# First chunk of a Mamba block: channel projections over four PSUM banks, gate projections moved into the first slots, their weights loaded into a buffer of later gates

## The chip, the cores and the metric

One core of one Trainium2 chip runs the whole program. The metric is device time in microseconds. The engines are named as in the profile: PE is TensorE, DVE is VectorE, ACT is ScalarE, POOL is GpSimd, SP is SyncE, which here only issues transfers. All data is float32.

## What is computed

The kernel computes two residual layers over 4 sequences of 1024 tokens with 512 features. The change touches only the first, a Mamba mixer with 1024 channels (8 blocks of 128, called units `e`), 16 states and a convolution of 4 taps:

```
proj = einsum('blh,he->bel', layernorm(x), W_in);  hidden, gate = split(proj)
hidden = silu(conv4(hidden) + conv_bias)
dt, B, C = split(hidden^T @ W_x);   dts = softplus(dt @ W_dt + b_dt)
state = exp(dts * A) * state + dts * B * hidden;   y = sum_n(state_n * C_n)
y = (y + hidden * D) * silu(gate);  x1 = x + layernorm(y^T @ W_out)
```

The second layer (a mixture of 32 experts with a shared one) follows in `tail` and is the same in both kernels.

## The kernel before

The mixer works through the 4096 tokens in 8 chunks of 512, two per sequence. The main loop of a chunk, called `now`, has 64 slots: 8 units `e` of 8 groups `g`, each group two of the 16 states. In a slot, ACT makes the decays of two states (L635) in a PSUM bank of `a_p`, POOL the input term (L453) in `h_buf`, DVE scans (L956), DVE or POOL multiplies with C (L967, L466), and PE sums over the states with an identity matrix (L810). `h_buf` is a ring of 8 slots: an input term waits until PE has summed the group eight before. Unit `e` starts on POOL with `input_of` (L443), which needs `dts` of that unit: PE projects dt (L797, `dt_of_unit` in slot 2), ACT makes the softplus (L614 to L619, slot 5), DVE adds (`finish_dt`, L946, slot 6).

Beside this, hand-written tables of slots place the work of the next chunk, called `ready`: layer norm and transposes (`LN1_*`), channel projection (`PROJECT`), last tap (`TAP`), convolution on DVE (`CONV`), gate projection (`GATE`), both Silus, the products with `W_x`. `done` is the chunk before, whose end is worked off. Every engine runs its own copy of the slots in order and waits on semaphores.

Before the first chunk's loop there is a prologue (`slot(None, Chunk(0, 0), None)`), in which nothing overlaps but the work of that one chunk. SP loads x, parameters and weights; `wp` and `wg` hold two packs each of channel and gate weights, and the pack after the next is loaded when a projection has ended. PE then does, for each of the 8 units, the channel projection into bank `hid_p` (`project`, L750) and the gate projection into bank `out_p` (`project_gate`, L763). ACT takes the last tap (L574) and three edge columns (L580) out of `hid_p`, DVE does the other taps (L930), ACT applies Silu to the channel (L586) and to the gate (L593), the latter into `gy[:, half]`. The next channel projection waits until the convolution has read `hid_p`:

```
pe.wait_ge(a_tap, ch.unit(e))
pe.wait_ge(v_conv, conv_all(ch, e - 1) if e else conv_count(ch, 0, 0))
```

After all units come the products with `W_x`: dt (`times_dt`, L774), whose first one waits for the last convolution (it writes `hid_p`), and B and C (`times_bc`, L787). ACT copies both out (L607, L601), SP stores B and C to HBM and reads them back, spread to all 128 partitions, in sixteen transfers of 512 KB (`spread`, L335), B and C of a group in turn.

In slot 0 of a chunk's loop SP issues the four loads of the next chunk's x (`load_x`, L315); DVE reads them in slots 1 and 2 (`ln1_stats`, L917), and ACT normalises in slots 4 and 5 (`ln1_norm`, L524 to L549). ACT keeps one set of function tables loaded; Silu lies in another set than Exp and Ln, so after a slot with a Silu the program loads the set for Exp and Ln by hand (L711, in the prologue L669); the compiler places every other load.

Of the kernel before, what the change touches and what calls it, by code (L numbers as in the profile page):

```python
# [12 lines left out]
P = 128  # L13
# [6 lines left out]
CH = 512  # L20
# [23 lines left out]
GATE = [35, 38, 42, 45, 49, 52, 56, 59]  # L44
SILU_GATE = [s + 4 for s in GATE]


# [10 lines left out]

OUT_PARTS = {3: (0, 3), 4: (3, 6), 5: (6, 8)}

# [75 lines left out]
def mixer(nc, ident, eps, x, wpack, w_x, wgate, params, w_dt, w_out, xe_d, x1_d, xf_d, xft_d, bc_d):  # L136

    with ExitStack() as ctx:
# [49 lines left out]
        s_w = [sem("wpack0_loaded"), sem("wpack1_loaded")]  # L188
        s_wg = [sem("wgate0_loaded"), sem("wgate1_loaded")]
        s_x = [sem(f"x_in{j}_loaded") for j in range(TT)]  # L190
        s_x1 = sem("x1_loaded")
# [57 lines left out]
        def first(ch):  # L249
            return isinstance(ch.pair, int) and ch.at(1) == 0  # L250

        def last(ch):
            return isinstance(ch.pair, int) and ch.at(1) == NCHUNK - 1

        def out_bank(ch, j):
# [35 lines left out]
        def _(sp):  # L291
# [68 lines left out]
            def slot(now, ready, done):  # L360
                if now is None and ready is not None:
                    for j in range(TT):
                        load_x(ready, j)
                    sp.dma_start(par[:], params).then_inc(s_par, 16)
                    for e in range(2):
                        load_pack(e, e, 0)
                        load_gate(ready, e)
                    sp.dma_start(wx_sb[:], w_x).then_inc(s_wx, 16)
                    sp.dma_start(wdt_sb[:], w_dt).then_inc(s_wdt, 16)
                    sp.dma_start(wout_sb[:], w_out).then_inc(s_const, 16)  # L370
                    for e in range(ET):
                        load_pack(e + 2, (e + 2) % ET, e + 1)
                        if e + 2 < ET:
                            load_gate(ready, e + 2)
                    store_bc(ready)
                    for g in range(NG):
                        spread(ready, g)
                    return
# [9 lines left out]
                for s in range(SLOTS):  # L388
                    if ready is not None:
                        if s == 0:  # L390
                            for j in range(TT):
                                load_x(ready, j)
                        for e in range(ET):
                            if s == PROJECT[e] + 3:
                                load_pack(now.unit(ET + e + 2), (e + 2) % ET, now.unit(ET + e + 1))
                            if s == (GATE[e - 2] + 3 if e > 1 else 28):
                                load_gate(ready, e)
                        if s == 60:
                            store_bc(ready)
                            for g in range(NG):  # L400
                                spread(ready, g)
                    if done is not None:
                        for j in range(TT):
                            if s == 8 * j + 8:
                                load_x1(done, j)
                            if s == 8 * j + 11:
                                store_x1(done, j)
                            if s == 8 * j + 15:
                                store_xf(done, j)
                            if s == 8 * j + 18:  # L410
                                store_xft(done, j)
# [93 lines left out]
        def _(act):  # L505
# [59 lines left out]
            def last_tap(ch, e):  # L565

                act.wait_ge(t_hid, ch.unit(e + 1))
                if not first(ch):
# [4 lines left out]
                at = TAPS - 1 if ch.half else 0  # L573
                ins = nc.scalar.activation(hs_of(ch, e)[:, at:], hid_p[:, at:], ACT.Identity,  # L574
                                           scale=par[:, e, TAPS - 1:TAPS], bias=par[:, e, TAPS:TAPS + 1])
                if ch.half == 0:
                    if e == 0:

                        act.wait_ge(v_conv, conv_count(ch, 0, 0))
                    ins = nc.scalar.activation(edge[:, e, :], hid_p[:, CH - TAPS + 1:CH], ACT.Identity,  # L580
                                               scale=par[:, e, 0:1], bias=par[:, e, TAPS:TAPS + 1])
# [6 lines left out]
            def silu_gate(ch, e):  # L588
                act.wait_ge(t_gp, ch.unit(e + 1))
                if e == 0:  # L590

                    act.wait_ge(t_out, ch.at(TT, -TT))
                nc.scalar.activation(gy[:, ch.half, e, :], out_p[:], ACT.Silu).then_inc(a_gs, 1)  # L593

# [64 lines left out]
            def slot(now, ready, done):  # L659
                if now is None and ready is not None:  # L660
# [4 lines left out]
                    for e in range(ET):  # L665
                        last_tap(ready, e)
                        silu_hidden(ready, e)
                        silu_gate(ready, e)
                    nc.scalar.preload_act_table_set(EXP_LN_SET)  # L669
# [10 lines left out]
                for s in range(SLOTS):  # L680
# [6 lines left out]
                    if done is not None:  # L687
                        for j in range(TT):
                            if s == 8 * j + 9:
                                finish_hat(done, j)  # L690
                            if s == 8 * j + 13:
                                finish_xf(done, j)
                            if s == 8 * j + 17:
                                xft_copy(done, j)
                    if ready is None:
                        continue
                    for j in range(TT):
# [25 lines left out]
        def _(pe):  # L723
# [16 lines left out]
            def project(ch, e, half):  # L740
                if half == 0:
# [4 lines left out]

                    pe.wait_ge(a_tap, ch.unit(e))
                    pe.wait_ge(v_conv, conv_all(ch, e - 1) if e else conv_count(ch, 0, 0))
                for k in range(half * KH // 2, (half + 1) * KH // 2):
                    mm = nc.tensor.matmul(hid_p[:], wp[:, e % 2, k * P:(k + 1) * P], xnt[:, k, :],  # L750
                                          start=(k == 0), stop=(k == KH - 1))
# [3 lines left out]
            def project_gate(ch, e, half):  # L755
                if half == 0:
                    pe.wait_ge(s_wg[e % 2], ch.at(16 * ET // 2, 16 * (e // 2 + 1)))
                    pe.wait_ge(a_gs, ch.unit(e))
                    if e == 0:

                        pe.wait_ge(v_c, ch.at(FIN, 5 * (TT - 1) + 3 - 2 * FIN))
                for k in range(half * KH // 2, (half + 1) * KH // 2):
                    mm = nc.tensor.matmul(out_p[:], wg[:, e % 2, k * P:(k + 1) * P],  # L763
                                          xnt[:, k, :], start=(k == 0), stop=(k == KH - 1))
# [88 lines left out]
            def slot(now, ready, done):  # L853
                if now is None and ready is not None:
                    for j in range(TT):
                        ln1_transpose(now, ready, j)
                    for e in range(ET):
                        for half in range(2):
                            project(ready, e, half)
                        for half in range(2):  # L860
                            project_gate(ready, e, half)
                    for e in range(ET):
# [16 lines left out]
                for s in range(SLOTS):  # L879
                    e, g = divmod(s, NG)  # L880
                    if e + 1 < ET and g == DT_OF_UNIT[0]:
                        dt_of_unit(now, ready, done, e)
                    if ready is not None:
                        for j in range(TT):
                            if s == LN1_TURN[j]:
                                ln1_transpose(now, ready, j)
                        for q in range(ET):
                            for half in range(2):
                                if s == PROJECT[q] + half:
                                    project(ready, q, half)  # L890
                                if s == GATE[q] + half:
                                    project_gate(ready, q, half)
                        for q in TIMES_DT.get(s, ()):
# [5 lines left out]
                    if done is not None:  # L899
                        if e < TT and g in OUT_PARTS:  # L900
                            project_out(done, e, OUT_PARTS[g])
                        if 1 <= e <= TT and g == 6:
                            xf_transpose(now, done, e - 1)
                    sum_states(now, e, g)
# [5 lines left out]
        def _(dve):  # L910
# [11 lines left out]
            def convolve(ch, e):  # L922
# [11 lines left out]
                if ch.half:  # L934
                    step(into[:, 0:TAPS - 1], hid_p[:, 0:TAPS - 1], TAPS - 1, edge[:, e, :])
                for s in range(1, TAPS):
                    step(into[:, s:], hid_p[:, 0:CH - s], TAPS - 1 - s, into[:, s:])
                if ch.half == 0:
                    for s in range(TAPS - 2, 0, -1):
                        step(edge[:, e, 0:s], hid_p[:, CH - s:CH], TAPS - 1 - s, edge[:, e, 0:s], s < TAPS - 2)  # L940
                assert made[0] == CONV_STEPS[ch.half]
# [53 lines left out]
            def slot(now, ready, done):  # L995
# [15 lines left out]
                for s in range(SLOTS):  # L1011
# [20 lines left out]
                    if done is not None:  # L1032
                        for j in range(TT):
                            if s == 8 * j + 7:
                                finish_stats(done, j)
                            if s == 8 * j + 10:
                                finish_add(done, j)
# [818 lines left out]
```

## Time and profile before

| what | before |
|---|---|
| median of 3 runs | 3041.68 us (3039.85 to 3045.01) |
| the profiled execution | 3043.11 us, span 3041.5 us, mean granted clock 0.95 |
| PE, POOL, DVE, ACT busy | 89%, 72%, 72%, 48% of the span |
| prologue, first chunk's loop | 0 to some 100 us, some 100 to 345 us |

A row of a timeline gives start, length, engine, line, operation, out<-in and, in brackets, how long the engine had been idle before and what ended that. Rows that follow each other are merged, so one row can stand for several instructions (xN). A matmul in float32 counts as two of PE's instructions. A row of the windows view gives the busy time of each engine in a stretch, the granted TensorE clock as a share of the full 2.4 GHz, and the transfer engines' share and rate.

### The profile page before, as it was taken

How to read it: one execution, taken by the hardware profiler on the slowest of the kernel's cores; microseconds unless marked ns; L12 is line 12 of the kernel's file. 1: busy time of each engine (PE TensorE's matmuls, PEld its weight loads, DVE VectorE, ACT ScalarE, POOL GpSimd, SP SyncE). 2: the span in 40 equal slices, each digit the busy share in tenths (PEclk: the TensorE clock that was granted, in tenths of full speed). 3: DMA queues.
4: the chain of work that ended last, by engine and by line, in shares of the span. 5: the costliest groups of instructions: out<-in, count | busy, mean ns of one | idle time of the engine just before them, and what ended most of it. 6: DMA issues, size and time to landing. Idle time of an engine off the chain costs nothing. (4 is left out here: it accounts for less than half of the span.)

```text
span 3041.5 us, 27992 instructions
## 1 busy us (share of the span) xinstructions
PE 2700.2 (89%) x6880; PEld 1244.5 (41%) x6880; DVE 2175.4 (72%) x2766; ACT 1458.0 (48%) x2543; POOL 2187.1 (72%) x1270
## 2 busy tenths in 40 slices
PE   7578988988988898898889889987779998999998
PEld 3233333333433333343333334333345555666443
DVE  2489888988878898897898889899624331222666
ACT  3346655755655575565556656655321111221433
POOL 0499988989988898998889999999704443000774
PEclk9799999999999999999999999998878999999999
DMA  3422501131140113114011311300044232887542
GB/s 117 156 100 80 198 25 52 32 133 45 49 141 25 52 32 133 47 47 141 32 46 32 132 56 42 122 31 25 4 188 177 98 115 91 272 270 241 180 128 84
DMA packets 130506, 301.81 MB, mean 99 GB/s; under 512 B 22849, under 2 KB 23105, under 8 KB 125857
## 3 DMA queue, kind: packets, MB, share of 16 engines
q1 hardware_dynamic: 96928, 243.61, 23.9%
q0 software_dynamic: 25088, 39.59, 3.8%
q10 hardware_dynamic: 8320, 16.78, 1.5%
q8 instruction: 54, 0.88, 0.1%
q14 instruction: 116, 0.94, 0.1%
HBM read 243.05 MB, written 101.19 MB: 113 GB/s over the span
## 5 line engine op out<-in xcount | busy, mean ns | idle before, releaser
L453 POOL TENSOR_TENSOR h_buf<-dtu,b_bc 128x1024 f32<-128x1024 f32 x512 | 1196.3, 2358 | 17.4 <-POOL dtu L443 7.7
L810 PE MATMUL y_p<-h_buf,ident 128*128 128x512 f32 x2048 | 1007.3, 625 | 97.6 <-POOL h_buf L466 93.4
L635 ACT ACTIVATE a_p<-dts,par 128x512 f32<-128x512 f32 x1024 | 662.9, 681 | 699.7 <-DVE h_buf L967 502.1
L810 PEld LDWEIGHTS y_p<-h_buf,ident 128*128 128x128 f32 x2048 | 398.7, 200 | 638.4 <-issue 453.9
L466 POOL TENSOR_TENSOR h_buf<-h_buf,c_bc 128x1024 f32<-128x1024 f32 x256 | 603.4, 2357 | 74.8 <-DVE h_buf L956 64.5
L956 DVE TENSOR_TENSOR_SCAN a_p<-a_p,state,h_buf 128x512 f32<-128x512 f32 x256 | 314.4, 1274 | 45.0 <-ACT a_p L635 36.8
L956 DVE TENSOR_TENSOR_SCAN h_buf<-a_p,state,h_buf 128x512 f32<-128x512 f32 x256 | 311.7, 1266 | 30.9 <-POOL h_buf L453 18.0
L956 DVE TENSOR_TENSOR_SCAN a_p<-a_p,h_buf 128x512 f32<-128x512 f32 x256 | 299.1, 1214 | 46.8 <-ACT a_p L635 41.5
L967 DVE TENSOR_TENSOR h_buf<-a_p,c_bc 128x1024 f32<-128x1024 f32 x256 | 311.7, 1217 | 3.3
L956 DVE TENSOR_TENSOR_SCAN h_buf<-a_p,h_buf 128x512 f32<-128x512 f32 x256 | 295.9, 1204 | 21.9 <-POOL h_buf L453 14.2
L750 PE MATMUL hid_p<-xnt,wp 128*128 128x512 f32 x512 | 255.1, 625 | 58.4 <-DVE edge L930 33.0
L1236 POOL DMA_INDIRECT xe_scratch<-xf_rows,route_slot x128 | 127.2, 994 | 190.0 <-DVE route_slot L1447 105.1
L763 PE MATMUL out_p<-xnt,wg 128*128 128x512 f32 x512 | 240.1, 594 | 4.1 <-ACT gy L593 3.8
L824 PE MATMUL out_p<-wout_sb,gy 128*128 128x512 f32 x448 | 209.7, 601 | 0.0
L1508 POOL DMA_DIRECT2D ye_scratch<-yo x32 | 23.0, 718 | 235.0 <-DVE yo L1593 220.0
L803 PE MATMUL y_p<-hs,skip 128*128 128x512 f32 x128 | 84.0, 742 | 120.5 <-DVE gy L973 120.4
L1683 POOL DMA_INDIRECT rows<-ye_scratch,route_slot x128 | 146.6, 1145 | 60.8 <-issue 54.2
L930 DVE SCALAR_TENSOR_TENSOR hs<-hid_p,par,hs 128x511 f32<-128x511 f32 (+2 forms) x192 | 143.3, 746 | 54.5 <-ACT edge L580 48.8
L443 POOL TENSOR_TENSOR dtu<-dts,hs 128x512 f32<-128x512 f32 x64 | 81.3, 1271 | 138.3 <-DMA b_bc<-bc_scratch 90.4
L750 PEld LDWEIGHTS hid_p<-xnt,wp 128*128 128x128 f32 x512 | 95.9, 195 | 203.1 <-issue 127.4
L763 PEld LDWEIGHTS out_p<-xnt,wg 128*128 128x128 f32 x512 | 96.1, 190 | 130.2 <-issue 130.2
L1585 DVE TENSOR_TENSOR hid<-bank_p,relu 128x512 f32<-128x512 f32 x32 | 22.1, 691 | 166.3 <-ACT relu L1567 166.3
(165 smaller groups left out, 3147.0 us busy)
## 6 DMA issues: line engine op xcount, KB each, us to landing
b_bc<-bc_scratch SPq DMA_DIRECT2D x64, 512.0 KB, 6.9
c_bc<-bc_scratch SPq DMA_DIRECT2D x64, 512.0 KB, 6.8
we<-in_wexp SPq DMA_DIRECT2D x32, 1024.0 KB, 7.1
wp<-in_wpack SPq DMA_DIRECT2D x66, 256.0 KB, 2.7
wg<-in_wgate SPq DMA_DIRECT2D x64, 256.0 KB, 2.7
xe_scratch<-xft ACTq DMA_DIRECT2D x8, 2048.0 KB, 7.5
xe<-xe_scratch SPq DMA_DIRECT2D x32, 512.0 KB, 4.0
ye_scratch<-yo POOLq DMA_DIRECT2D x32, 512.0 KB, 7.4
```

The source lines that it names most:

```text
L453: nc.gpsimd.tensor_tensor(h_buf[:, g % RING], dtu[:, e % 2, :].unsqueeze(1).to_broadcast((P, GN, CH)), b_bc[:, g * GN:(g + 1) * GN, :], AL ...
L466: nc.gpsimd.tensor_tensor(h_buf[:, g % RING], h_buf[:, g % RING], c_bc[:, g * GN:(g + 1) * GN, :], ALU.mult).then_inc(g_cp, 1)
L635: nc.scalar.activation(bank_of(g, k), dts[:, e % 2, :], ACT.Exp, scale=a_neg[:, e, n:n + 1]).then_inc(a_exp, 1)
L750: mm = nc.tensor.matmul(hid_p[:], wp[:, e % 2, k * P:(k + 1) * P], xnt[:, k, :], start=(k == 0), stop=(k == KH - 1))
L763: mm = nc.tensor.matmul(out_p[:], wg[:, e % 2, k * P:(k + 1) * P], xnt[:, k, :], start=(k == 0), stop=(k == KH - 1))
L810: mm = nc.tensor.matmul(y_p[:], ident[:], h_buf[:, g % RING, k, :], start=False, stop=(g == NG - 1 and k == GN - 1))
L824: mm = nc.tensor.matmul(out_bank(ch, j), gy[:, ch.half, k, j * P:(j + 1) * P], wout_sb[:, k, :], start=(k == 0), stop=(k == ET - 1))
L930: V.scalar_tensor_tensor(out, taken, par[:, e, tap:tap + 1], added, op0=ALU.mult, op1=ALU.add).then_inc(v_conv, 1)
L956: V.tensor_tensor_scan(h if g in POOL_GROUPS[e] else bank_of(g, k), bank_of(g, k), h, state[:, e, n:n + 1] if ch.half else 0.0, ALU.mult, ...
L967: V.tensor_tensor(h_buf[:, g % RING], a_p[:, (g % BANKS) * GN:(g % BANKS + 1) * GN, :], c_bc[:, g * GN:(g + 1) * GN, :], ALU.mult).then_in ...
L1236: nc.gpsimd.indirect_dma_start(xe_d, bass.IndirectOffsetOnAxis(ap=keep_slot[:, r * TT + j, k:k + 1].bitcast(U32), axis=0), xf[:, r % 2, j, ...
L1683: nc.gpsimd.indirect_dma_start(rows[:, k % RING_F, n, :], None, ye_d, bass.IndirectOffsetOnAxis(ap=keep_slot[:, order[k], n:n + 1].bitcast ...
```

## The change

In the first chunk alone the channel projections write the four banks of `a_p` in turn (these are free until the loop), so a projection waits for the convolution four units before. The gate projections leave the prologue: PE does all eight at slot 0 of the first chunk's loop, ahead of the sums, alternating between `out_p` and `hid_p`; ACT applies their Silu in slots 1 to 4, two in each, and loads the table for Exp and Ln by hand behind each pair. Their weights are no longer loaded through `wg`: eight loads go, behind the third channel pack reloaded, into `gy[:, 1]`, which is the place of the second chunk's gates. The Silu of a channel is issued one unit later on ACT. The four loads of the second chunk's x move from slot 0 to the end of the prologue's list on SP, ahead of the store of B and C. The transpose of the second chunk's first tile waits for all eight gate Silus, as it uses `hid_p`. Elsewhere formulas for slots were replaced by tables with the same values (`OUT`, `FIN_*`, `XF_*`), left out below.

```diff
+FIRST_GATE = [64] * ET
+FIRST_SILU_GATE = [65, 65, 66, 66, 67, 67, 68, 68]
...
+        def gate_slot(ch, q):
+            return FIRST_GATE[q] if first(ch) else GATE[q]
+        def silu_slot(ch, q):
+            return FIRST_SILU_GATE[q] if first(ch) else SILU_GATE[q]
+        def hid_bank(ch, e):
+            return a_p[:, e % (BANKS * GN), :] if first(ch) else hid_p[:]
+        def gate_bank(ch, e):
+            return hid_p[:] if first(ch) and e % 2 else out_p[:]
+        def gate_weights(ch, e):
+            return gy[:, 1, e, :] if first(ch) else wg[:, e % 2, :]
@@ SP, prologue @@
                     for e in range(2):
                         load_pack(e, e, 0)
-                        load_gate(ready, e)
...
                     for e in range(ET):
                         load_pack(e + 2, (e + 2) % ET, e + 1)
-                        if e + 2 < ET:
-                            load_gate(ready, e + 2)
+                        if e == 2:
+                            for q in range(ET):
+                                sp.dma_start(gate_weights(ready, q), wgate[q]).then_inc(s_first, 16)
+                    for j in range(TT):
+                        load_x(ready.next(), j)
                     store_bc(ready)
@@ SP, loop @@
-                        if s == 0:
+                        if s == 0 and not first(now):
                             for j in range(TT):
                                 load_x(ready, j)
@@ ACT, prologue @@
                     for e in range(ET):
                         last_tap(ready, e)
-                        silu_hidden(ready, e)
-                        silu_gate(ready, e)
+                        if e:
+                            silu_hidden(ready, e - 1)
+                    silu_hidden(ready, ET - 1)
@@ ACT, loop (behind decay and softplus, ahead of ln1_norm) @@
+                    own = [q for q in range(ET) if s + SLOTS == silu_slot(now, q)]
+                    for q in own:
+                        silu_gate(now, q)
...
-                    if s in SILU or s in SILU_GATE:
+                    if own or s in SILU or s in SILU_GATE:
                         nc.scalar.preload_act_table_set(EXP_LN_SET)
@@ PE, ln1_transpose @@
                 if j == 0:
                     pe.wait_ge(a_dt, ch.at(1, 0))
+                    if now is not None and first(now):
+                        pe.wait_ge(a_gs, ET)
@@ PE, project @@
-                    pe.wait_ge(a_tap, ch.unit(e))
-                    pe.wait_ge(v_conv, conv_all(ch, e - 1) if e else conv_count(ch, 0, 0))
+                    if first(ch):
+                        if e >= BANKS * GN:
+                            pe.wait_ge(a_tap, e - BANKS * GN + 1)
+                            pe.wait_ge(v_conv, conv_all(ch, e - BANKS * GN))
+                    else:
+                        pe.wait_ge(a_tap, ch.unit(e))
+                        pe.wait_ge(v_conv, conv_all(ch, e - 1) if e else conv_count(ch, 0, 0))
@@ PE, project_gate @@
-                    pe.wait_ge(s_wg[e % 2], ch.at(16 * ET // 2, 16 * (e // 2 + 1)))
-                    pe.wait_ge(a_gs, ch.unit(e))
+                    if first(ch):
+                        pe.wait_ge(s_first, 16 * ET)
+                    else:
+                        pe.wait_ge(s_wg[e % 2], ch.at(16 * ET // 2, 16 * (e // 2 + 1 - ET // 2)))
+                    if not first(ch):
+                        pe.wait_ge(a_gs, ch.unit(e))
+                    elif e >= 2:
+                        pe.wait_ge(a_gs, e - 1)
+                    elif e == 1:
+                        pe.wait_ge(a_dt, 1)
@@ PE, prologue @@
                         for half in range(2):
                             project(ready, e, half)
-                        for half in range(2):
-                            project_gate(ready, e, half)
@@ PE, loop (ahead of the sums) @@
+                    for q in range(ET):
+                        for half in range(2):
+                            if s + SLOTS == gate_slot(now, q):
+                                project_gate(now, q, half)
```

## Rows read from the trace of the kernel before

**Rows 1.** Windows view, prologue, unit 0, unit 1, units 3 to 7.
```profile
core 0: us, PE busy (x) PEld busy (x) DVE busy (x) ACT busy (x) POOL busy (x), PEclk, DMA share, GB/s
18.60:81.20 62.60, 58.54 (x128) 24.30 (x128) 20.72 (x40) 17.34 (x32) 0.00 (x0) 1.00 0.22 59
...
100.60:148.40 47.80, 16.28 (x30) 6.82 (x31) 23.82 (x30) 18.20 (x36) 29.82 (x17) 0.68 0.60 230
148.40:178.50 30.10, 23.04 (x54) 9.57 (x52) 27.01 (x29) 16.35 (x26) 29.68 (x17) 0.89 0.19 71
...
208.65:340.00 131.35, 119.59 (x263) 49.34 (x264) 120.25 (x137) 81.01 (x116) 127.52 (x74) 0.97 0.27 92
```

**Rows 2.** Timeline of PE, end of prologue's rounds and start of unit 0.
```profile
23.88 3.60 PE L763 MATMUL out_p<-xnt,wg 128*128 128x512 f32 x8
27.98 3.67 PE L750 MATMUL hid_p<-xnt,wp 128*128 128x512 f32 x8 [0.50 <-DVE edge L930]
...
81.24 7.11 PE L774 MATMUL hid_p<-hs,wx_sb 128*128 128x512 f32 x16 [0.50 <-DVE edge L930]
88.27 7.05 PE L787 MATMUL misc_p<-hs,wx_sb 128*32 128x512 f32 x16
...
96.97 1.02 PE L803 MATMUL y_p<-hs,skip 128*128 128x512 f32 x2
113.07 5.97 PE L810 MATMUL y_p<-h_buf,ident 128*128 128x512 f32 x8 [15.07 <-POOL h_buf L466]
```

**Rows 3.** Timeline of DVE in unit 0.
```profile
110.42 1.22 DVE L967 TENSOR_TENSOR h_buf<-a_p,c_bc 128x1024 f32<-128x1024 f32 x1
127.07 0.69 DVE L917 BATCH_NORM_STATS2 st<-x_in 128x6 f32<-128x512 f32 x1 [15.44 <-DMA x_in<-in_x]
```

**Rows 4.** Timelines of ACT and of POOL in unit 0.
```profile
100.52 2.52 ACT L635 ACTIVATE a_p<-dts,par 128x512 f32<-128x512 f32 x4 [0.76 <-DVE dts L946]
...
137.01 1.30 ACT L635 ACTIVATE a_p<-dts,par 128x512 f32<-128x512 f32 x2 [2.01 <-DVE h_buf L967]
...
140.72 0.19 ACT L524 ACTIVATE neg_in<-mv_in 128x2 f32<-128x2 f32 x1
...
141.88 1.52 ACT L549 ACTIVATE x_in<-x_in,shift_in,rstd_in 128x512 f32<-128x512 f32 x2
...
148.42 1.27 POOL L443 TENSOR_TENSOR dtu<-dts,hs 128x512 f32<-128x512 f32 x1 [1.58 <-DVE dts L946]
```

**Rows 5.** Groups by form of PE, prologue: count, busy us, mean ns, idle before.
```profile
L763 PE MATMUL out_p<-xnt,wg 128*128 128x512 f32 x64 | 28.8, 592 | 0.0
```

**Rows 6.** Timeline of SP's queue, first pack reloaded.
```profile
24.08 0.33 SPq L295 DMA_DIRECT2D wp<-in_wpack  x1
```

**Rows 7.** Timelines of ACT and DVE, last round of the prologue.
```profile
77.34 0.78 ACT L574 ACTIVATE hs<-hid_p,par 128x512 f32<-128x512 f32 x1 [2.71 <-PE hid_p L750]
...
78.40 2.31 DVE L930 SCALAR_TENSOR_TENSOR hs<-hid_p,par,hs 128x511 f32<-128x511 f32 x3 [4.91 <-ACT edge L580]
80.63 0.46 DVE L930 SCALAR_TENSOR_TENSOR edge<-hid_p,par,edge 128x2 f32<-128x2 f32 x2
```

**Rows 8.** Transfer issues at 24 us: KB each, us from issue to landing.
```profile
wp<-in_wpack SPq DMA_DIRECT2D x1, 256.0 KB, 2.6
```

**Rows 9.** Windows view, first loads.
```profile
4.00:6.00 2.00, 0.00 (x0) 0.00 (x0) 0.00 (x0) 0.00 (x0) 0.00 (x0) 1.00 1.03 274
...
8.00:10.00 2.00, 0.00 (x0) 0.00 (x0) 1.79 (x6) 0.81 (x5) 2.00 (x7) 1.00 1.06 405
```

**Rows 10.** Windows view, where the granted clock falls and rises again.
```profile
100.50:101.00 0.50, 0.00 (x0) 0.00 (x0) 0.00 (x0) 0.48 (x1) 0.43 (x1) 0.60 0.74 197
...
117.50:118.00 0.50, 0.50 (x2) 0.28 (x1) 0.00 (x0) 0.00 (x0) 0.12 (x1) 0.83 1.04 418
```

**Rows 11.** Timeline of ACT, a table load behind Silus and the decays after it.
```profile
298.53 1.28 ACT L711 ACT_TABLE_LOAD   x1
299.82 2.52 ACT L635 ACTIVATE a_p<-dts,par 128x512 f32<-128x512 f32 x4
```

**Rows 12.** The page's first part, PE: busy us, share, instructions.
```profile
PE 2700.2 (89%) x6880; PEld 1244.5 (41%) x6880; DVE 2175.4 (72%) x2766; ACT 1458.0 (48%) x2543; POOL 2187.1 (72%) x1270
```

More of the change, by code:

```diff
@@ L56 @@
 DT_OF_UNIT = (2, 5, 6, 7)
-OUT_PARTS = {3: (0, 3), 4: (3, 6), 5: (6, 8)}
+OUT_PARTS = ((0, 3), (3, 6), (6, 8))
+OUT = [[8 * j + 3, 8 * j + 4, 8 * j + 5] for j in range(4)]
+FIN_STATS = [7, 15, 23, 31]
+FIN_HAT = [9, 17, 25, 33]
+FIN_ADD = [10, 18, 26, 34]
+FIN_XF = [13, 21, 29, 37]
+XF_TURN = [14, 22, 30, 38]
+XF_COPY = [17, 25, 33, 41]
 EARLY = 4
@@ L189, in mixer @@
         s_wg = [sem("wgate0_loaded"), sem("wgate1_loaded")]
+        s_first = sem("first_gates_loaded")
         s_x = [sem(f"x_in{j}_loaded") for j in range(TT)]
@@ L395, in slot @@
                                 load_pack(now.unit(ET + e + 2), (e + 2) % ET, now.unit(ET + e + 1))
-                            if s == (GATE[e - 2] + 3 if e > 1 else 28):
+                            if s == (min(GATE[e - 2] + 3, 59) if e > 1 else 28):
                                 load_gate(ready, e)
@@ L403, in slot @@
                         for j in range(TT):
-                            if s == 8 * j + 8:
+                            if s == FIN_ADD[j] - 2:
                                 load_x1(done, j)
-                            if s == 8 * j + 11:
+                            if s == FIN_ADD[j] + 1:
                                 store_x1(done, j)
-                            if s == 8 * j + 15:
+                            if s == FIN_XF[j] + 2:
                                 store_xf(done, j)
-                            if s == 8 * j + 18:
+                            if s == XF_COPY[j] + 1:
                                 store_xft(done, j)
@@ L573, in last_tap @@
                 at = TAPS - 1 if ch.half else 0
-                ins = nc.scalar.activation(hs_of(ch, e)[:, at:], hid_p[:, at:], ACT.Identity,
+                ins = nc.scalar.activation(hs_of(ch, e)[:, at:], hid_bank(ch, e)[:, at:], ACT.Identity,
                                            scale=par[:, e, TAPS - 1:TAPS], bias=par[:, e, TAPS:TAPS + 1])
@@ L579, in last_tap @@
                         act.wait_ge(v_conv, conv_count(ch, 0, 0))
-                    ins = nc.scalar.activation(edge[:, e, :], hid_p[:, CH - TAPS + 1:CH], ACT.Identity,
+                    ins = nc.scalar.activation(edge[:, e, :], hid_bank(ch, e)[:, CH - TAPS + 1:CH], ACT.Identity,
                                                scale=par[:, e, 0:1], bias=par[:, e, TAPS:TAPS + 1])
@@ L592, in silu_gate @@
                     act.wait_ge(t_out, ch.at(TT, -TT))
-                nc.scalar.activation(gy[:, ch.half, e, :], out_p[:], ACT.Silu).then_inc(a_gs, 1)
+                nc.scalar.activation(gy[:, ch.half, e, :], gate_bank(ch, e), ACT.Silu).then_inc(a_gs, 1)
             def bc_copy(ch):
@@ L688, in slot @@
                         for j in range(TT):
-                            if s == 8 * j + 9:
+                            if s == FIN_HAT[j]:
                                 finish_hat(done, j)
-                            if s == 8 * j + 13:
+                            if s == FIN_XF[j]:
                                 finish_xf(done, j)
-                            if s == 8 * j + 17:
+                            if s == XF_COPY[j]:
                                 xft_copy(done, j)
+                    own = [q for q in range(ET) if s + SLOTS == silu_slot(now, q)]
+                    for q in own:
+                        silu_gate(now, q)
                     if ready is None:
+                        if own:
+                            nc.scalar.preload_act_table_set(EXP_LN_SET)
                         continue
@@ L745, in project @@
                         pe.wait_ge(a_xnt, ch.tile(TT))
-                    pe.wait_ge(a_tap, ch.unit(e))
-                    pe.wait_ge(v_conv, conv_all(ch, e - 1) if e else conv_count(ch, 0, 0))
+                    if first(ch):
[5 more added lines that the diff above has]
+                        pe.wait_ge(v_conv, conv_all(ch, e - 1) if e else conv_count(ch, 0, 0))
                 for k in range(half * KH // 2, (half + 1) * KH // 2):
-                    mm = nc.tensor.matmul(hid_p[:], wp[:, e % 2, k * P:(k + 1) * P], xnt[:, k, :],
+                    mm = nc.tensor.matmul(hid_bank(ch, e), wp[:, e % 2, k * P:(k + 1) * P], xnt[:, k, :],
                                           start=(k == 0), stop=(k == KH - 1))
@@ L762, in project_gate @@
                 for k in range(half * KH // 2, (half + 1) * KH // 2):
-                    mm = nc.tensor.matmul(out_p[:], wg[:, e % 2, k * P:(k + 1) * P],
+                    mm = nc.tensor.matmul(gate_bank(ch, e), gate_weights(ch, e)[:, k * P:(k + 1) * P],
                                           xnt[:, k, :], start=(k == 0), stop=(k == KH - 1))
@@ L882, in slot @@
                         dt_of_unit(now, ready, done, e)
+                    for q in range(ET):
+                        for half in range(2):
+                            if s + SLOTS == gate_slot(now, q):
+                                project_gate(now, q, half)
+                            if ready is not None and s == GATE[q] + (half if GATE[q] < SLOTS - 1 else 0):
+                                project_gate(ready, q, half)
                     if ready is not None:
@@ L890, in slot @@
                                     project(ready, q, half)
-                                if s == GATE[q] + half:
-                                    project_gate(ready, q, half)
                         for q in TIMES_DT.get(s, ()):
@@ L899, in slot @@
                     if done is not None:
[L900 to L903, printed above, removed]
+                        for j in range(TT):
+                            for part, at in zip(OUT_PARTS, OUT[j]):
+                                if s == at:
+                                    project_out(done, j, part)
+                            if s == XF_TURN[j]:
+                                xf_transpose(now, done, j)
                     sum_states(now, e, g)
@@ L934, in convolve @@
                 if ch.half:
-                    step(into[:, 0:TAPS - 1], hid_p[:, 0:TAPS - 1], TAPS - 1, edge[:, e, :])
+                    step(into[:, 0:TAPS - 1], hid_bank(ch, e)[:, 0:TAPS - 1], TAPS - 1, edge[:, e, :])
                 for s in range(1, TAPS):
-                    step(into[:, s:], hid_p[:, 0:CH - s], TAPS - 1 - s, into[:, s:])
+                    step(into[:, s:], hid_bank(ch, e)[:, 0:CH - s], TAPS - 1 - s, into[:, s:])
                 if ch.half == 0:
                     for s in range(TAPS - 2, 0, -1):
-                        step(edge[:, e, 0:s], hid_p[:, CH - s:CH], TAPS - 1 - s, edge[:, e, 0:s], s < TAPS - 2)
+                        step(edge[:, e, 0:s], hid_bank(ch, e)[:, CH - s:CH], TAPS - 1 - s, edge[:, e, 0:s], s < TAPS - 2)
                 assert made[0] == CONV_STEPS[ch.half]
@@ L1033, in slot @@
                         for j in range(TT):
-                            if s == 8 * j + 7:
+                            if s == FIN_STATS[j]:
                                 finish_stats(done, j)
-                            if s == 8 * j + 10:
+                            if s == FIN_ADD[j]:
                                 finish_add(done, j)
```

## The prediction

> **What bounds the kernel now.** I read the table of stages first [rows 1]. Before 100.6 us only TensorE has long work: from 18.6 to 81.2 it is busy 58.5 of 62.6 us, VectorE 20.7, ScalarE 17.3, GpSimd nothing. From 148.4 on the first chunk's loop belongs to GpSimd, 29.68 of 30.10 us in unit 1 and 127.5 of 131.35 us from unit 3 to the chunk's end. Between the two lies unit 0 (100.6 to 148.4), where nobody is full: TensorE 16.3 of 47.8 us, GpSimd 29.8. So two stretches can give time: the prologue, and the idle part of unit 0. What follows 148.4 is a chain of data without a clock of its own; a start moved by some us moves the end by as much.
>
> Next the timeline of TensorE in the prologue [rows 2]. Eight rounds stand in series: channel projection, gate projection, then a wait of 0.5 us on VectorE's last step on `edge`. The gate projection hides most of tap and convolution of the same unit, because both use `hid_p` alone. After round eight come the products with W_x, 81.24 to 95.32. I call that end T.
>
> Last, unit 0 in the timelines of VectorE, ScalarE and GpSimd. VectorE stands 15.44 us until the second chunk's x lands at 127.07 [rows 3], since these four loads are queued on SP behind the sixteen spreads. Then ScalarE works through slots 4 to 7, and GpSimd's `input_of` of unit 1 starts at 148.42 [rows 4], T + 53.1. From there GpSimd is full. My two numbers are thus how far T moves, and what becomes of the 53.1.
>
> **The prologue.** A projection of eight matmuls takes 3.60 us of which the last is 0.592 [rows 2, 5]; seven starts in 3.01, so one projection behind the other costs 8 x 0.43 = 3.44. The first is done at 24.08, when SP issues the next pack [rows 6]. With four banks nothing else holds the second to eighth: tap to end of convolution is 77.34 to 81.09, 3.75 us, of which VectorE has 2.7 [rows 7], below 3.44 a unit. Seven more end at 24.08 + 24.1 = 48.2, if the weights are there.
>
> They are, but for one. A pack is issued when the projection two before it ends and lands 2.6 us later [rows 8], within 3.44. But behind pack 4 (issued 31.0, landed 33.6) SP now queues all eight gate packs, 2.1 MB, and pack 5 stands behind them, with 2.36 MB to move in all. At the 405 GB/s of 8 to 10 us [rows 9], which holds packs of this shape, that ends at 39.4; projection 4 ends at 37.8. Stall 1.6 us. Ends: none, and 4.4 at the 274 GB/s of 4 to 6 us [rows 9]; a gain is excluded, as a pack can't be early. Packs 6 and 7 are in time again.
>
> So projection 7 ends at 49.8, its convolution 3.75 later at 53.5, and the W_x products start at 53.7 instead of 81.24: 27.6 us earlier. Their wait for the last convolution was left as it was, though they write a bank that is now free, so TensorE idles 3.8 us there. After work ended at 97.99 the granted clock fell to half between 100.5 and 101.0; after work resumed at 113.07 it came back between 117.5 and 118.0, some 4.6 us on [rows 2, 10]. I charge 4.6 us at the lower level, 1.2 GHz, which loses 2.3. Ends: nothing, and 7.0, if the first sixteen products all ran low. T moves by 27.6 - 2.3 = 25.3.
>
> Free items. The two gate packs that no longer load early stood behind both channel packs. The eight issues on SP, 0.33 each [rows 6], take 2.7 together, less than their data. GpSimd's own queue keeps its order. The four x loads stand ahead of the store of B and C and the spreads, but go out at about 50, some 20 us before that store. Gate weights land by 40, needed at 72. From chunk 1 on the new tables name the same slots as the formulas before: nothing.
>
> **Unit 0.** Times from here are after T. Decays of slots 0 and 1 end at 7.7 as before (100.52 + 2.52) [rows 4]. TensorE starts the gates at 1.65, where the skip term of unit 0 started [rows 2]; gates 0 and 1 end at 5.1 and 8.6. Gate q waits for the Silu of q - 2. On ScalarE every slot from 1 to 4 now holds a load of Silu's table, two Silus of 0.58, and a load back. A load is 1.28 and what follows starts 0.01 after it [rows 11]. Slot 1: 7.7 + 1.28 + 1.16 + 1.28 = 11.4. Slot 2: its decay needs the scan of slot 0, done by 11.4, and takes 1.3 to 12.7; Silu 2 follows at 14.6; gate 3 ends at 16.6 (gates 2 on run back to back from 9.6, when the first Silu frees its bank), Silu 3 and the load reach 18.4. Slot 3: the decay waits for the C product of slot 1, done at 16.3 [rows 3], so no wait; gates 4 and 5 end at 20.1 and 23.6; 25.5. Slot 4: gates 6 and 7 end at 27.1 and 30.6, Silu 7 at 31.2.
>
> In slot 4 the first LN1 pair comes before the hand-written load. It takes 1.16 + 1.52 us [rows 4], and its Ln and Exp find Silu's table. Which set the compiler then picks no row shows: between no further load and two (one for Ln alone, one for Exp). I take two, 2.6 us, as the code asks for each function by itself. Slot 4 ends at 31.2 + 2.7 + 2.6 + 1.3 = 37.8. The Trainium skill, "ScalarE activation tables: per-element evaluation and per-set limits", section "Table sets in the compiler and the runtime", says the back end picks in each block the set serving the longest run; by that one set would serve both, and the sum would be 1.3 us better. No row here shows it.
>
> From the decay of slot 5 to `input_of` of unit 1 the order is as before: 137.01 to 148.42, 11.4 us [rows 4]. TensorE has dt of unit 1 ready at 35.8 (gate 7 at 30.6, skip term, two sums, dt), before ScalarE asks at 39. So `input_of` starts at 49.2 to 49.4 instead of 53.1: 3.7 gained. Behind the new waits stand, on ScalarE, the decays of slots 2 to 5 and so VectorE's scans; on TensorE the sums of slots 0 to 4, needed only when GpSimd's ring of eight comes round in unit 1. The 15.44 us on x are gone, but Silus and table loads fill most of that room: they are what is late next.
>
> **Sum.** 27.6 - 2.3 + 3.7 = 29.0. The profiled execution took 3043.11 (span 3041.5), so 3014.1; it stands 1.4 above the median of the three runs, 3041.68, hence **3012.7**.
>
> **Rivals.** (a) *A table switch costs more than its record*: if ScalarE also empties itself, a switch is about twice 1.28. The same walk with 2.56 in each place ends slots 1 to 3 at 14.0, 21.6 and 29.1, Silu 7 at 34.1 and slot 4 at 44.5 rather than 37.8, since TensorE's pace no longer hides it: gain 22.3, time 3019.4. For: ten more switches on the chain. Against: the decay starts 0.01 us after a load [rows 11]. The Trainium skill, "ScalarE: Activation LUTs", section "What ACT_TABLE_LOAD costs", gives 1283 ns plus a drain of about 1380, 2.66 in all; by it the time would be some 3020, and the trace agrees with the first part alone.
> (b) *The gates stand in series with unit 0* (slower): TensorE heads its queue with eight gates, each pair waiting on a ScalarE that switches tables, and if unit 0 has no room for this, 8 x 3.44 + 10 x 1.28 = 40.3 us are added against 25.3 saved: +15.0, 3056.7. It decides once `input_of` of unit 1 starts later than T + 78.4. For: TensorE is the busiest engine of the whole span, 89% [rows 12]. Against: it is idle 31.5 of 47.8 us just there [rows 1].
> (c) *The shift is lost later*: the loop meets something that doesn't move with it, time as before, 3041.7. Against: GpSimd is full from unit 1 on and waits for data alone [rows 1].
>
> **Numbers.** Forecast 0.78, (a) 0.12, (b) 0.06, (c) 0.04. The forecast's bounds: best, no stall, clock kept, no extra loads: 1.6 + 2.3 + 2.6 more, 3006; worst, stall 4.4 and some more time at the low clock, 3017 to 3020. With (a) and a scatter of runs of 3039.85 to 3045.01 the range is 3005 to 3022. About 0.2%, 6 us, is what a measurement can tell from no change: faster 0.90, same 0.04, slower 0.06.
>
> **What would show it.** W_x products from about 54; one gap of 1 to 4 us before projection 5, none before others; a clock at half after 53; gates in one row at T + 1.65 to T + 31; eight to ten table loads in slots 1 to 4; no wait of VectorE on x; `input_of` of unit 1 some 49 after T and at about 119; the same pace from there. It is wrong if T comes later than 73, or if the 49 is over 60.

## The result

The changed kernel takes 3012.74 us in the median of 4 runs (3009.42 to 3018.05), the kernel before 3043.35 in 4 runs; the ratio is 0.9898, 95% interval 0.9874 to 0.9922. Executions of one kernel lie up to 13 us apart (3030.09 to 3043.48 in experiment 1), so small differences are read here from places within a trace, not from times alone. The profiled execution of the changed kernel took 3018.05, 25.1 less than the one of before (3043.11).

TensorE's timeline of the changed kernel, prologue and start of unit 0:

```profile
18.56 20.30 PE L790 MATMUL a_p<-xnt,wp 128*128 128x512 f32 x40 [0.77 <-ACT xnt L589]
41.96 11.99 PE L790 MATMUL a_p<-xnt,wp 128*128 128x512 f32 x24 [3.10 <-DMA wp<-in_wpack]
57.89 8.80 PE L822 MATMUL hid_p<-hs,wx_sb 128*128 128x512 f32 x16 [3.94 <-DVE edge L982]
66.62 7.05 PE L835 MATMUL misc_p<-hs,wx_sb 128*32 128x512 f32 x16
...
75.32 3.60 PE L811 MATMUL out_p<-xnt,gy 128*128 128x512 f32 x8
...
83.44 3.67 PE L811 MATMUL out_p<-xnt,gy 128*128 128x512 f32 x8 [1.09 <-ACT gy L620]
...
100.68 3.60 PE L811 MATMUL hid_p<-xnt,gy 128*128 128x512 f32 x8
104.12 1.02 PE L851 MATMUL y_p<-hs,skip 128*128 128x512 f32 x2
...
108.41 1.02 PE L845 MATMUL misc_p<-dt_t,wdt_sb 128*128 128x512 f32 x2
```

The first five projections (40 matmuls) run without a gap. Then TensorE waits 3.10 us for pack 5, and 3.94 us for the last convolution. T, the end of the products with W_x, is 66.62 + 7.05 = 73.67 instead of 95.32 [rows 2]. The eight gates stand in one row behind it, with one wait of 1.09 for the first Silu, and end at T + 30.6; dt of unit 1 is projected at T + 34.7.

The timelines of ScalarE (slots 1 and 4) and GpSimd in unit 0:

```profile
81.41 1.28 ACT L620 ACT_TABLE_LOAD   x1
82.70 0.60 ACT L620 ACTIVATE gy<-out_p 128x512 f32<-128x512 f32 x1
83.19 0.59 ACT L620 ACTIVATE gy<-hid_p 128x512 f32<-128x512 f32 x1
83.80 1.28 ACT L744 ACT_TABLE_LOAD   x1
85.10 1.38 ACT L662 ACTIVATE a_p<-dts,par 128x512 f32<-128x512 f32 x2
...
105.02 1.28 ACT L552 ACT_TABLE_LOAD   x1
106.32 0.30 ACT L552 ACTIVATE rstd_in<-mv_in,eps 128x2 f32<-128x2 f32 x1
106.63 1.28 ACT L554 ACT_TABLE_LOAD   x1
...
110.21 1.28 ACT L744 ACT_TABLE_LOAD   x1
111.51 1.30 ACT L662 ACTIVATE a_p<-dts,par 128x512 f32<-128x512 f32 x2
...
122.92 1.27 POOL L470 TENSOR_TENSOR dtu<-dts,hs 128x512 f32<-128x512 f32 x1 [5.54 <-DVE dts L998]
```

Ln (L552) and Exp (L554) each got a load of its own. The load by hand that closes slot 4 ends at 111.5, T + 37.8, and `input_of` of unit 1 starts at 122.92, T + 49.25, where it was T + 53.1 [rows 4]. VectorE reads x at 90.92 without a wait (15.44 us before [rows 3]). From there the pace is the old one: in the windows view (columns as in [rows 1]) GpSimd is busy 29.71 of 30.12 us in unit 1 and 127.48 of 130.88 from unit 3 on.

```profile
122.90:153.02 30.12, 22.49 (x52) 9.79 (x50) 27.05 (x30) 16.27 (x26) 29.71 (x18) 0.89 0.19 71
...
183.12:314.00 130.88, 119.26 (x263) 49.50 (x264) 120.36 (x137) 81.02 (x116) 127.48 (x75) 0.97 0.27 93
```

From `input_of` of unit 1 to the end of the span it is 2893.1 us before (3041.5 - 148.42) and 2893.5 after. So the whole gain stands by then: 25.50 us at that place, 21.65 of them from T and 3.85 from unit 0.

### The profile page after: what moved, and what is told of

Same layout as the page of the kernel before. It is cut to its first block and busy times, and to the rows that moved or that the text cites. A ratio compares the mean times of both kernels' runs of the same rounds, so it can differ in the third digit from the quotient of the medians.

```text
span 3016.4 us, 28007 instructions
## 1 busy us (share of the span) xinstructions
PE 2700.8 (90%) x6880; PEld 1246.7 (41%) x6880; DVE 2174.0 (72%) x2766; ACT 1470.8 (49%) x2553; POOL 2189.9 (73%) x1270
## 5 line engine op out<-in xcount | busy, mean ns | idle before, releaser
L790 PE MATMUL hid_p<-xnt,wp 128*128 128x512 f32 x448 | 222.8, 621 | 55.8 <-DVE edge L982 29.3
L811 PE MATMUL out_p<-xnt,wg 128*128 128x512 f32 x448 | 211.3, 594 | 4.1 <-ACT gy L620 3.8
L790 PEld LDWEIGHTS hid_p<-xnt,wp 128*128 128x128 f32 x448 | 83.5, 194 | 181.2 <-issue 105.6
L1324 PE MATMUL bank_p<-xfc,sup 128*128 128x512 f32 x256 | 135.0, 691 | 5.4 <-DMA sdown<-in_sdown_t 5.4
L872 PEld LDWEIGHTS out_p<-wout_sb,gy 128*128 128x128 f32 x448 | 87.5, 196 | 110.3 <-issue 110.3
```

The source lines that it names most:

```text
L790: mm = nc.tensor.matmul(hid_bank(ch, e), wp[:, e % 2, k * P:(k + 1) * P], xnt[:, k, :], start=(k == 0), stop=(k == KH - 1))
L811: mm = nc.tensor.matmul(gate_bank(ch, e), gate_weights(ch, e)[:, k * P:(k + 1) * P], xnt[:, k, :], start=(k == 0), stop=(k == KH - 1))
L872: mm = nc.tensor.matmul(out_bank(ch, j), gy[:, ch.half, k, j * P:(j + 1) * P], wout_sb[:, k, :], start=(k == 0), stop=(k == ET - 1))
L1324: mm = nc.tensor.matmul(up_p[n % 3][:].rearrange("p (i t) -> p i t", i=TT), sup[:, k, m * P:(m + 1) * P], xfc[:, c % 2, :, k * P:(k + 1) * P],
```

## The experiments

My theory: sixteen projections in series on TensorE bound the prologue; gates that leave it are worth what they took there only if the banks let the channel projections close up; unit 0 has room for them but little more. Rivals: the banks alone, or the gates alone, are the change; or x, freed from the queue, is.

**1. The banks alone.** The kernel before, with `hid_bank` and the new waits of `project`, and all else as it was.

```diff
-                    pe.wait_ge(a_tap, ch.unit(e))
-                    pe.wait_ge(v_conv, conv_all(ch, e - 1) if e else conv_count(ch, 0, 0))
+                    if first(ch):
+                        if e >= BANKS * GN:
+                            pe.wait_ge(a_tap, e - BANKS * GN + 1)
+                            pe.wait_ge(v_conv, conv_all(ch, e - BANKS * GN))
```

> The kernel before with only the four banks for the first chunk's channel projections; gate projections stay in the prologue, x of chunk 1 is loaded in slot 0 as before. Theory 1 (TensorE's sixteen projections in series bound the prologue, so banks give nothing until the gates leave): a round is 16 x 0.43 = 6.9 us instead of 7.61, the W_x products start about 6 us earlier (75 instead of 81), unit 0 still takes 53 us from their end to input_of of unit 1; time 6 us below the kernel before (ratio 0.998). Rival (the four banks are the change, the move of the gates only follows): more than 20 us below the kernel before.

Measured: 3038.18 against 3040.73, ratio 0.9989 (0.9979 to 1.0000). TensorE, then GpSimd:

```profile
24.64 3.60 PE L771 MATMUL out_p<-xnt,wg 128*128 128x512 f32 x8
28.07 3.60 PE L758 MATMUL a_p<-xnt,wp 128*128 128x512 f32 x8
...
76.81 7.10 PE L782 MATMUL hid_p<-hs,wx_sb 128*128 128x512 f32 x16 [0.50 <-DVE edge L938]
...
144.24 1.27 POOL L446 TENSOR_TENSOR dtu<-dts,hs 128x512 f32<-128x512 f32 x1 [1.59 <-DVE dts L954]
```

Channel and gate projections alternate without a gap. The W_x products start 4.4 us earlier, not 6: seven rounds of 6.87 instead of 7.61 save 5.2, and the first projection ended 0.8 later. `input_of` of unit 1 starts 4.2 earlier than in [rows 4], 53.35 after T, so unit 0 is as before. The medians, 2.6 apart, hardly tell this from no change. The rival falls: the banks by themselves take away little more than the 0.5 us waits on `edge` [rows 2].

**2. The gates alone.** The changed kernel with one bank.

```diff
         def hid_bank(ch, e):
-            return a_p[:, e % (BANKS * GN), :] if first(ch) else hid_p[:]
+            return hid_p[:]
...
-                    if first(ch):
-                        if e >= BANKS * GN:
-                            pe.wait_ge(a_tap, e - BANKS * GN + 1)
-                            pe.wait_ge(v_conv, conv_all(ch, e - BANKS * GN))
-                    else:
-                        pe.wait_ge(a_tap, ch.unit(e))
-                        pe.wait_ge(v_conv, conv_all(ch, e - 1) if e else conv_count(ch, 0, 0))
+                    pe.wait_ge(a_tap, ch.unit(e))
+                    pe.wait_ge(v_conv, conv_all(ch, e - 1) if e else conv_count(ch, 0, 0))
```

The order of the channel's Silu on ScalarE was put back with it.

> The changed kernel with one bank again for the channel projections (each waits for the convolution before it); gates, their weights and x as changed. Theory 1: a round is projection 3.44 + tap and convolution 3.75 + 0.2 = 7.4 at the high clock, nearly the 7.61 of before, as the gate only filled a wait; TensorE idles 4 us a round, so its clock falls and rounds get longer: the W_x products start between 80 and 95, unit 0 takes 49.3; time from 5 us below to 10 us above the kernel before. Rival (the 28.8 us of gates taken out of the prologue are the gain, whatever the banks): about 25 us below the kernel before.

Measured: 3058.33 against 3040.73, ratio 1.0060 (1.0047 to 1.0073), slower than the kernel before. The rival falls. That rounds get longer as the clock falls was the theory's; the size was a miss, as I had allowed no more than 95 for the start of the W_x products, which is 100.80, and no more than 10 us over the kernel before, where it is 17.6. TensorE's timeline:

```profile
28.98 6.37 PE L783 MATMUL hid_p<-xnt,wp 128*128 128x512 f32 x8 [3.94 <-DVE edge L975]
39.29 6.33 PE L783 MATMUL hid_p<-xnt,wp 128*128 128x512 f32 x8 [3.94 <-DVE edge L975]
...
100.80 9.73 PE L815 MATMUL hid_p<-hs,wx_sb 128*128 128x512 f32 x16 [3.94 <-DVE edge L975]
```

And its windows in one round, with the granted clock third from the end:

```profile
34.00:35.00 1.00, 1.00 (x3) 0.29 (x1) 0.00 (x0) 0.00 (x0) 0.00 (x0) 0.79 0.00 0
35.00:36.00 1.00, 0.35 (x1) 0.00 (x0) 0.00 (x0) 0.61 (x1) 0.00 (x0) 1.00 0.00 0
...
38.00:39.00 1.00, 0.00 (x0) 0.00 (x0) 0.95 (x3) 0.00 (x0) 0.00 (x0) 0.50 0.00 0
```

A round is 10.3 us, not 7.4. In each the engine idles 3.94 us, the granted clock falls to half before it starts again and returns only near the end of the projection, which takes 6.3 instead of 3.6. In the kernel before, where the gate projection filled that wait, the granted clock stood at 1.00 over all the rounds [rows 1]. Unit 0 is as in the changed kernel: `input_of` at 166.76, T + 49.24 (T is 117.52).

**3. x late.** The changed kernel with the loads of x back in slot 0.

```diff
-                    for j in range(TT):
-                        load_x(ready.next(), j)
                     store_bc(ready)
...
-                        if s == 0 and not first(now):
+                        if s == 0:
```

> The changed kernel with the four loads of chunk 1's x back in slot 0, behind the sixteen spreads. Theory 1 (in unit 0 two chains are nearly level, VectorE's wait on x and ScalarE's Silus): VectorE waits on x until some 31.7 us after the end of the W_x products, the decay of slot 4 on ScalarE starts 11 us later, input_of of unit 1 starts 58 us after that end instead of 49.3; 9 us above the changed kernel. Rival (ScalarE's table loads and Silus alone set unit 0, x was hidden): 49.3, no difference to the changed kernel.

Measured: 3021.34, ratio to the kernel before 0.9941 (0.9927 to 0.9955). T is 74.30. VectorE and GpSimd:

```profile
106.41 0.69 DVE L967 BATCH_NORM_STATS2 st<-x_in 128x6 f32<-128x512 f32 x1 [15.01 <-DMA x_in<-in_x]
...
132.09 1.27 POOL L468 TENSOR_TENSOR dtu<-dts,hs 128x512 f32<-128x512 f32 x1 [5.53 <-DVE dts L996]
```

The wait on x is back, until T + 32.1, and unit 0 takes 57.8 us instead of 49.25. So the early x is worth 8.5 us here; without it unit 0 would have become longer than the 53.1 of before.

**4. Packs first.** The gate weights behind pack 7.

```diff
-                        if e == 2:
+                        if e == 5:
                             for q in range(ET):
```

> The changed kernel with the eight gate packs queued behind channel pack 7 instead of pack 4. Theory 1 (the gap before projection 5, 3.10 us, is pack 5 behind 2.1 MB of gate weights, and the fall of the clock that follows costs another 1.7): no gap, no fall of the clock before projection 7 ends, W_x products 4.8 us earlier, time 4.8 us below the changed kernel. Rival (the gap moves to another place, or the gate weights then come too late for the first gate projection): no gain.

Measured: 3010.17, ratio to the kernel before 0.9901 (0.9883 to 0.9918). All eight projections run through and end at 49.0, where they ended at 53.95 in the changed kernel (41.96 + 11.99):

```profile
18.71 30.29 PE L790 MATMUL a_p<-xnt,wp 128*128 128x512 f32 x64 [0.77 <-ACT xnt L589]
52.94 9.64 PE L822 MATMUL hid_p<-hs,wx_sb 128*128 128x512 f32 x16 [3.94 <-DVE edge L982]
```

The gap was the gate weights ahead of pack 5, and it doesn't come back elsewhere. The W_x products start 4.95 us earlier than in the changed kernel, where 4.8 were expected. They then took 9.64 behind the same wait of 3.94, not 8.80, so T is 69.56, 4.1 earlier; the medians show 2.6, within their scatter.

**5. The changed kernel again**, as a measure for the next three.

> The changed kernel itself, as the measure for the three below on the same chip: about 29 us below the kernel before, W_x products ending between 70 and 75, input_of of unit 1 at 49.25 after that.

Measured: 3014.42, ratio 0.9911 (0.9896 to 0.9926). T is 71.19 and `input_of` at 120.44, again 49.25 apart. The gap before projection 5 was 3.02, but the clock did not fall there: the 24 matmuls behind it took 10.57 us, where the first profile has 11.99.

```profile
18.72 19.16 PE L790 MATMUL a_p<-xnt,wp 128*128 128x512 f32 x40 [0.77 <-ACT xnt L589]
40.91 10.57 PE L790 MATMUL a_p<-xnt,wp 128*128 128x512 f32 x24 [3.02 <-DMA wp<-in_wpack]
```

**6. One table.** The load by hand right behind the gate Silus, so that in slot 4 it stands ahead of Ln and Exp.

```diff
                     for q in own:
                         silu_gate(now, q)
+                    if own:
+                        nc.scalar.preload_act_table_set(EXP_LN_SET)
                     if ready is None:
-                        if own:
-                            nc.scalar.preload_act_table_set(EXP_LN_SET)
                         continue
...
-                    if own or s in SILU or s in SILU_GATE:
+                    if s in SILU or s in SILU_GATE:
                         nc.scalar.preload_act_table_set(EXP_LN_SET)
```

> The changed kernel with the load by hand right behind the gate Silus, ahead of the layer norm of slot 4, so that Ln and Exp find their set. Theory 1 (unit 0 is set by ScalarE's chain, a table load is worth its 1.28): two loads fewer, 2.6 us; input_of of unit 1 starts 46.7 after the end of the W_x products instead of 49.25; 2.6 us below the changed kernel. Rival (a), a switch costs twice its record: 5 us. Rival, TensorE's dt of unit 1 sets unit 0: nothing.

Measured: 3010.06, ratio to the kernel before 0.9892 (0.9877 to 0.9907). ScalarE in slot 4, then GpSimd:

```profile
107.35 1.28 ACT L727 ACT_TABLE_LOAD   x1
108.64 0.20 ACT L551 ACTIVATE neg_in<-mv_in 128x2 f32<-128x2 f32 x1
108.75 0.28 ACT L552 ACTIVATE rstd_in<-mv_in,eps 128x2 f32<-128x2 f32 x1
109.06 0.20 ACT L554 ACTIVATE rstd_in<-rstd_in 128x2 f32<-128x2 f32 x1
...
122.63 1.27 POOL L470 TENSOR_TENSOR dtu<-dts,hs 128x512 f32<-128x512 f32 x1 [5.53 <-DVE dts L998]
```

Unit 0 is 46.54 us (T at 76.09), 2.71 shorter: two loads at 1.35. ScalarE's chain sets unit 0, and a switch costs its record and little beside it. The 4.4 us between the medians is more than that and within scatter.

**7. dt early.** The first dt product no longer waits for the last convolution in the first chunk.

```diff
                     pe.wait_ge(s_wx, 16)
-                    pe.wait_ge(v_conv, conv_all(ch, ET - 1))
+                    if not first(ch):
+                        pe.wait_ge(v_conv, conv_all(ch, ET - 1))
```

> The changed kernel without the wait of the first dt product on the last convolution in the first chunk (its bank is free there). Theory 1 (TensorE idles 3.94 us at that wait and then runs the first products at half clock, 8.73 instead of 7.03): products follow projection 7 at once, no fall of the clock, end of the W_x products 5.6 us earlier, 5.6 us below the changed kernel. Rival (the products then wait one by one for the channel Silus, the last of which comes 4.4 us after projection 7): less than 2 us.

Measured: 3008.84, ratio 0.9899 (0.9885 to 0.9912), 5.6 below experiment 5. TensorE:

```profile
42.27 13.36 PE L790 MATMUL a_p<-xnt,wp 128*128 128x512 f32 x24 [3.69 <-DMA wp<-in_wpack]
55.47 7.03 PE L823 MATMUL hid_p<-hs,wx_sb 128*128 128x512 f32 x16
62.43 7.05 PE L836 MATMUL misc_p<-hs,wx_sb 128*32 128x512 f32 x16
```

The dt products start with the end of projection 7 and take 6.96 us (55.47 to 62.43) instead of 8.73. From the end of the projections to T it is 13.85 us; in both profiles of the changed kernel it is 19.7, so 5.9 are gone, where 5.6 were expected. The Silus don't hold the products one by one.

**8. All three together**, the edits of experiments 4, 6 and 7.

> The changed kernel with the gate packs behind pack 7, the load by hand ahead of the layer norm, and the dt products without their wait. Theory 1 (the three costs lie one behind the other on the path): 4.8 + 2.6 + 5.6 = 13 us below the changed kernel, 42 us below the kernel before; end of the W_x products at about 63.4, input_of of unit 1 at 110. Rival (they share a cover, so that another wait takes their place): less than 9 us.

Measured: 3000.74 (2997.24 to 3008.91), ratio to the kernel before 0.9872 (0.9854 to 0.9890); 13.7 below experiment 5 and better than both kernels. TensorE, then GpSimd:

```profile
18.52 29.90 PE L790 MATMUL a_p<-xnt,wp 128*128 128x512 f32 x64 [0.77 <-ACT xnt L589]
48.26 7.03 PE L823 MATMUL hid_p<-hs,wx_sb 128*128 128x512 f32 x16
55.22 7.05 PE L836 MATMUL misc_p<-hs,wx_sb 128*32 128x512 f32 x16
...
108.82 1.27 POOL L470 TENSOR_TENSOR dtu<-dts,hs 128x512 f32<-128x512 f32 x1 [5.53 <-DVE dts L999]
```

From the first projection to T, TensorE's row is unbroken; T is 62.27, unit 0 46.55. `input_of` of unit 1 starts 11.6 us earlier than in experiment 5 (120.44). The three costs make 11.6: the gap of 3.0 in experiment 5, the 5.9 of experiment 7 and 2.7 for the two loads. So they lay one behind the other; the rest of the 13.7 between the medians is within their scatter.

## Why the prediction was right, and where its terms were off

The median came out where the forecast put it, but this owes something to luck: between the two profiled executions the gain is 25.1, not the 29.0 of my sum; the medians are 30.6 apart, and the difference lies within the scatter of the executions. At `input_of` of unit 1 the gain is 25.50 in that profile and 28.0 in the one of experiment 5. By its steps:

*The bound and the carrying.* Right. What the prologue and unit 0 gave was there at the end, give or take some us: in the ten profiled executions on record `input_of` of unit 1 starts anywhere from 108.82 to 166.76, and from there to the end it is 2887.4 to 2895.4 us. Rival (c) falls.

*Close-up of the channel projections.* Right in mechanism: 3.43 us a projection, no wait on banks. Experiments 1 and 2 show that neither half of the change does it alone.

*Pack 5.* Right in place, mis-sized: 3.10 us instead of 1.6. Pack 5, issued at 36.19 behind the gate packs, took 5.7 us to land, where a pack alone takes 2.6 [rows 8]; the transfers moved 332 GB/s in the window 35.0 to 41.9, not the 405 I took. And a term was missing: I charged a fall of the clock behind the second gap only. It fell behind this one too, and the first matmuls of projection 5 ran at half clock, another 1.5 us (11.99 against 10.5 for the 24 behind the gap). The windows of the changed kernel around both gaps:

```profile
41.50:42.00 0.50, 0.04 (x1) 0.04 (x1) 0.48 (x1) 0.00 (x0) 0.00 (x0) 0.50 0.12 45
44.50:45.00 0.50, 0.50 (x2) 0.29 (x1) 0.00 (x0) 0.00 (x0) 0.00 (x0) 0.63 0.00 0
58.50:59.00 0.50, 0.50 (x2) 0.10 (x1) 0.00 (x0) 0.50 (x1) 0.00 (x0) 0.52 0.76 287
61.50:62.00 0.50, 0.50 (x2) 0.32 (x1) 0.00 (x0) 0.00 (x0) 0.00 (x0) 0.56 0.00 0
```

The first projection also ended 1.08 later than in [rows 6] (25.16, by the issue of the next pack), which no edit asked for; in experiment 5 the first 40 matmuls took 19.16 instead of 20.30. Together: the W_x products start at 57.89, 23.35 earlier, not 27.6 (1.08 + 1.50 + 1.53 less, and 0.1 of rounding).

*Clock at the W_x products.* Right in kind: it fell 0.6 us after they began and was back 3.4 us later, where I had charged 4.6 at half. From their start to that of the next products it is 8.73 us instead of the 7.03 in [rows 2], a loss of 1.7 where I had 2.3. T moved by 21.65 instead of 25.3, to 73.67. That is past the 73 which I had named as a sign of error: in this execution the sum for the prologue failed by its own sign, through the first projection, the stall on pack 5 and the fall of the clock behind it, which the sum left out. Experiment 5, with neither the late first projection nor that fall, has 71.19.

*Unit 0.* Right: slot 4 ends at T + 37.8 and `input_of` starts at T + 49.25, as worked out. The load for Ln and the one for Exp both came. The Trainium skill, "ScalarE activation tables: per-element evaluation and per-set limits", section "Table sets in the compiler and the runtime", has the back end choose the set that serves the longest run; this trace differs, with a load of 1.28 ahead of each of the two. Experiment 6 shows that with the load by hand ahead of them neither gets one.

*Rival (a).* Falls: Silu starts 0.01 us after its load, and two loads less are 2.71 us. By the Trainium skill, "ScalarE: Activation LUTs", section "What ACT_TABLE_LOAD costs", with its drain they would be some 5.3, an estimate from its 2.66 a switch; the measurement decides.

*Rival (b).* Falls for the whole change, at T + 49.25 against the T + 78.4 from which it would have decided. That the room in unit 0 is narrow shows in experiment 3: with x late, unit 0 is longer than before the change.

## What to carry to other kernels

Before moving work off a full engine, look at what holds the work that stays: the gates filled a wait, and taking them out alone made the kernel slower; the wait had to go as well. Bulk queued ahead of a load that is needed soon delays it: here pack 5 landed 3.1 us later than a pack alone does, and TensorE waited 3.1; put bulk behind the last urgent load. And price a gap of 3 to 4 us on TensorE with the low clock after it: it followed 17 of the 18 such gaps in the prologues of these runs.

## What the runs showed of the hardware that I had not expected

The price of a gap differs between executions. Behind a wait of 3.0 to 3.7 us for pack 5 the same 24 matmuls took 11.99, 12.26, 10.57, 13.45 and 13.36 us (the changed kernel, experiments 3, 5, 6 and 7); at the high clock's pace of [rows 5] they would take 10.5. So the fall came in four of five, and cost 1.5 to 3.0 us. Behind the wait of 3.94 for the last convolution the first W_x products took 8.80 to 9.86 us in six executions, and 7.03 without the wait in experiments 7 and 8. What decides it was not tried.

Two executions of the changed kernel are 8.6 us apart (3018.05 and 3009.43). Of these 2.5 lie ahead of `input_of` of unit 1: 1.1 in the first five projections and 1.4 in the last three. The other 6.1 lie behind it: 2.1 up to `input_of` of the last unit of the last chunk (2129.12 and 2124.57) and 4.0 from there to the end. What makes them stays open.
